# Product loads that wait for the tiles with their own rows, by a tile number that the chip works out

## The chip, the cores and the metric

One core of a Trainium2 chip. The metric is device microseconds of one execution of the whole program. Five engines work side by side, each with its own queue of instructions: TensorE (PE), VectorE (DVE), ScalarE (ACT), GpSimd (POOL) and SyncE (SP), which only issues transfers here. They wait for each other on semaphores.

## The reference

Sixteen batches of 128 tokens with 128 features pass through a cross-attention block and then a mixture of 16 experts, of which each token uses 3:

```python
x = x + _L0_xattn_ref(_layernorm(x), ctx_1024, Wq, Wk, Wv, Wo, bo)      # 8 heads of 64
x = x + _L0_ffn_ref(_layernorm(x), gate, W1, b1, W2, b2)

# _L0_ffn_ref
raw_gate = softmax(x @ gate)                     # 16 experts
_, topk_idx = top_k(raw_gate, 3)
gate_topk = mask * raw_gate / sum over the three
hidden = relu(x @ W1[e] + b1[e])                 # 128 -> 256, per expert
expert_out = hidden @ W2[e] + b2[e]              # 256 -> 128
out = sum over e of gate_topk[e] * expert_out[e]
```

## The kernel before, in words

The attention stage runs over the 16 batches in a software pipeline (`pipeline(step)`). For each batch it also picks the three experts of each token and scatters the token's row, with its gate and its destination, three times into `lists` in HBM, one region for each expert (GpSimd's indirect transfers, `list_k`, L524). VectorE keeps a running count of rows for each expert in `earlier` (two buffers in turn): `earlier` after batch b is the count of the batches before it, still spread over the partitions; a matmul with `ones` sums it.

The expert stage works on 63 tiles of 128 list rows, each tile of one expert (`TILES`). The tiles are numbered round by round: the first tile of every expert, then the second of every expert that has one, and so on. 48 tiles would do if every tile were full; what is not needed for real rows is spare tiles at the end of the numbering, which compute on zeros. The numbers 0 to 15 (`EARLY`) are given out after 11 batches (`taken` counts them for each expert), the rest after the last batch, by VectorE's chain `filled`, `tiles_i`, `tiles_f`, `ordered`, `ordered_rest`, `tile_at`, `tile_hot`, `table` between the tile steps 7 to 10.

A tile step (`tile_step(s)`) is spread over the engines and over several tiles. SyncE loads tile s (`load_tile`, L442) into a buffer of its own. TensorE transposes it (L1207), multiplies by `w1` (L1221), transposes the hidden rows (L1230) and multiplies by `w2` (L1214). VectorE adds the biases (`hid` L812, `y_sb` L806). ScalarE copies, applies the relu and multiplies by the gate (`yg`, L630, 16 buffers). GpSimd scatters the 128 result rows to `results` in HBM by their destinations (`scatter`, L565), and `y_out[s % 16]` counts 16 up when they have landed.

The end: `load_products` (L403) waits until every tile's scatter has landed, and then loads the products of two batches at a time, 384 KB each, in eight groups g = 0 to 7: the even groups on SyncE's queue, the odd ones on ScalarE's. VectorE adds the three products of each token to `x1` (L1112, three adds a group, each waiting for the one before), and SyncE stores each group (L468). In every queue these stand behind the whole tile loop.

Of the kernel before, what the change touches and what calls it, by code (L numbers as in the profile page):

```python
# [11 lines left out]
I32 = mybir.dt.int32  # L12
U32 = mybir.dt.uint32
BF16 = mybir.dt.bfloat16
ALU = mybir.AluOpType
ACT = mybir.ActivationFunctionType
AX_X = mybir.AxisListType.X

P = 128
LN_EPS = 1e-5  # L20
TOP_K = 3


def xattn_moe(nc, x, ctx_in, wq, wk, wv, wo, bo, gate, w1, b1, w2, b2, out):
    B, N, D = x.shape
# [40 lines left out]
    ROW = D + 2  # L66
    GATE, DEST = D, D + 1
    ROWS = 3
    assert TILES < NEVER and B * N // P <= P // 8 and H == 2 * P and E == B == 16
    assert N == P and D == P and B % GRP == 0 and NH == 2 * HC  # L70

# [3 lines left out]
    with ExitStack() as ctx:  # L75
        def sb(name, shape, dt=F32):
            return ctx.enter_context(nc.sbuf_tensor(name, shape, dt))
# [4 lines left out]
        def sem(name):  # L82
            return ctx.enter_context(nc.semaphore(name))
# [46 lines left out]
        e_inv = [sb(f"e_inv{p}", [P, 1]) for p in range(2)]  # L130
        chosen = [sb(f"chosen{p}", [P, TOP_K, E]) for p in range(2)]
        mask = [sb(f"mask{p}", [P, E], BF16) for p in range(2)]
        earlier = [sb(f"earlier{p}", [P, E], BF16) for p in range(2)]
        place = [sb(f"place{p}", [P, E]) for p in range(2)]
        placed = [sb(f"placed{p}", [P, TOP_K, E]) for p in range(2)]
        slot = [sb(f"slot{p}", [P, TOP_K], I32) for p in range(2)]
# [191 lines left out]
        fill_base_ready = sem("fill_base_ready")  # L328
        fill_at_ready = sem("fill_at_ready")
        hot_ready = sem("hot_ready")  # L330
        table_ready = sem("table_ready")
        t_full = sem("t_full")
        full_step = sem("full_step")
        full_hot_ready = sem("full_hot_ready")
        own_ready = sem("own_ready")
        t_taken = sem("t_taken")
        taken_ready = sem("taken_ready")
        t_tab_a = sem("t_tab_a")
        table_a_ready = sem("table_a_ready")
# [36 lines left out]
        def is_tile(s):  # L376
            return 0 <= s < TILES

        def landed(eng, b):

            if b >= ROWS:
                eng.wait_ge(listed[b % ROWS], 16 * TOP_K * (b // ROWS))

# [11 lines left out]
        def fin(g):  # L395
            return slice(g * FIN, (g + 1) * FIN)

        def load_products(eng, first):

            for j in bufs:  # L400
                eng.wait_ge(y_out[j], 16 * len(range(j, TILES, BUFS)))
            for g in range(first, NF, 2):
                eng.dma_start(prod_sb[:, fin(g), :, :],  # L403
                              results[g * FIN * N * TOP_K:(g + 1) * FIN * N * TOP_K, :].rearrange(
                                  "(b n k) d -> n b k d", b=FIN, k=TOP_K)).then_inc(y_in[g], 16)

        block = ctx.enter_context(nc.Block())

        @block.sync
        def _(sp):  # L410
            sp.dma_start(x_sb[:, grp(0), :], x_v[:, grp(0), :]).then_inc(x_in[0], 16)
            sp.dma_start(wk_sb[:, :], wk).then_inc(wk_in, 16)
            sp.dma_start(wq_sb[:, :], wq).then_inc(wq_in, 16)
            load_c(sp, 1, 1)
            for g in range(1, NG):
                sp.dma_start(x_sb[:, grp(g), :], x_v[:, grp(g), :]).then_inc(x_in[g], 16)
            sp.dma_start(wo_sb[:, :, :], wo.rearrange("(c p) d -> p c d", p=P)).then_inc(wo_in, 16)
            sp.dma_start(gate_sb[:, :], gate).then_inc(gate_in, 16)
            sp.dma_start(bo_sb[:, :], bo.rearrange("(a d) -> a d", a=1).to_broadcast([P, D])).then_inc(bo_in, 16)

            def step(i, p):

                if live(i + 2):
                    if is_step(i, 0):
                        sp.wait_ge(t_c0, 1)
                    else:
                        sp.wait_ge(t_xc, i + 1)
                    load_c(sp, i + 2, p)
                if live(i):

                    sp.dma_start(w1_sb[:, bass.ds(i, 1), :], w1[bass.ds(i, 1), :, :].rearrange("e p h -> p e h")).then_inc(w_in, 16)
                    sp.dma_start(w2_sb[:, bass.ds(i, 1), :, :],
                                 w2[bass.ds(i, 1), :, :].rearrange("e (c p) d -> p e c d", p=P)).then_inc(w_in, 16)
                if is_step(i, 3):

                    sp.dma_start(b1_sb[:, :, :], b1.rearrange("(a e) h -> a e h", a=1).to_broadcast([P, E, H])).then_inc(b12_in, 16)
                    sp.dma_start(b2_sb[:, :, :], b2.rearrange("(a e) d -> a e d", a=1).to_broadcast([P, E, D])).then_inc(b12_in, 16)

            pipeline(step)

            def load_tile(s):
                sp.dma_start(xt[s][:, :], lists[bass.ds(rows[s], P), :]).then_inc(xt_in[s % BUFS], 16)  # L442

            rows = [None] * TILES
            sp.wait_ge(table_a_ready, 1)
            for r in range(ROWS):
                sp.wait_ge(listed[r], 16 * TOP_K * len(range(r, SURE, ROWS)))
            load_rows(sp, rows, 0, 0, EARLY, SPARE - P)
            for s in range(EARLY - 1):
                load_tile(s)  # L450
            sp.wait_ge(t_v, B)
            load_tile(EARLY - 1)

            for r in range(ROWS):
                sp.wait_ge(listed[r], 16 * TOP_K * len(range(r, B, ROWS)))
            sp.wait_ge(filled_in, 16)
            sp.wait_ge(spare_in, 16)
            sp.wait_ge(table_ready, 1)
            for s in range(EARLY, TILES):
                if s % BUFS == 0:  # L460
                    load_rows(sp, rows, 0, s, BUFS, SPARE + (IDLE - 1) * P)

                sp.wait_ge(xt_in[s % BUFS], 16 * (s // BUFS))
                load_tile(s)
            load_products(sp, 0)
            for g in range(NF):
                sp.wait_ge(sum_ready, g + 1)
                sp.dma_start(out_v[:, fin(g), :], x1[:, fin(g), :]).then_inc(out_done, 16)  # L468
            sp.wait_ge(out_done, 16 * NF)

        @block.gpsimd
        def _(pool):
# [5 lines left out]
            nc.gpsimd.memset(before[:, :], 1.0).then_inc(cast_ready, 1)  # L478
            nc.gpsimd.memset(zero[:, :], 0.0).then_inc(zeroed, 1)
            nc.gpsimd.memset(ones[:, :], 1.0).then_inc(const_ready, 1)  # L480
            nc.gpsimd.memset(earlier[0][:, :], 0.0).then_inc(const_ready, 1)
            nc.gpsimd.iota(expert_i[:, :], [[1, E]], base=0, channel_multiplier=0).then_inc(cast_ready, 1)

            def rstd1_of(g):
# [108 lines left out]
        def _(act):  # L593
# [114 lines left out]
            bring_rows(B - 1)  # L708
            for s in range(7, TILES + LAG2):
                tile_step(s)  # L710
            load_products(act, 1)

        @block.vector
        def _(dve):
# [60 lines left out]
            def choose(b):  # L775

                p = b % 2
                dve.wait_ge(topf_done, b + 1)
                nc.vector.tensor_tensor(chosen[p][:, :, :], top_f[p][:, :, None].to_broadcast([P, TOP_K, E]),
                                        expert_f[:, None, :].to_broadcast([P, TOP_K, E]), ALU.is_equal).then_inc(chosen_done, 1)  # L780
                dve.wait_ge(chosen_done, b + 1)
                with nc.allow_low_precision(reason="zeros and ones"):
                    nc.vector.tensor_reduce(mask[p][:, :], chosen[p][:, :, :].rearrange("p k e -> p e k"), AX_X,
                                            ALU.add).then_inc(mask_done, 1)
                dve.wait_ge(mask_done, b + 1)
                nc.vector.tensor_tensor(earlier[1 - p][:, :], earlier[p][:, :], mask[p][:, :], ALU.add).then_inc(earlier_done, 1)

            def landed_before(b):

# [224 lines left out]
            def normalise_probs(b, p, g, exps, ready):  # L1014
# [49 lines left out]
            choose(B - 1)  # L1064
            dve.wait_ge(earlier_done, B)
            nc.vector.tensor_copy(earlier_p[:, :, :],
                                  earlier[B % 2][:, :, None].to_broadcast([P, E, P // PART])).then_inc(repeated, 1)
            tile_step(6)
            dve.wait_ge(t_cnt, 1)
            dve.wait_ge(fill_base_ready, 1)  # L1070
            places(B - 1, o_ps[:, E:2 * E])
            nc.vector.tensor_tensor(fill_at[:, :], o_ps[:, 3 * E:3 * E + 1], fill_base[:, :], ALU.add).then_inc(fill_at_ready, 1)
            nc.vector.tensor_scalar(filled[:, :], o_ps[:, 2 * E:3 * E], float(P - 1), None, ALU.add).then_inc(filled_done, 1)
            slots(B - 1)

            dve.wait_ge(filled_done, 1)
# [18 lines left out]
            for c in range(3):  # L1095
# [3 lines left out]
            dve.wait_ge(t_tab, 1)  # L1099
            nc.vector.tensor_copy(table[0:1, :, EARLY:TILES],  # L1100
                                  o_ps[0:1, 0:2 * REST].rearrange("p (a t) -> p a t", a=2)).then_inc(table_ready, 1)
            for s in range(11, EARLY):
                tile_step(s)
            dve.wait_ge(table_ready, 1)
            for s in range(EARLY, TILES + LAG2):
                tile_step(s)
# [12 lines left out]
        def _(pe):  # L1119
# [34 lines left out]
            def count(b, to):  # L1154

                pe.wait_ge(earlier_done, b + 1)
                nc.tensor.matmul(to, before[:, :], mask[b % 2][:, :], start=True, stop=False)
                nc.tensor.matmul(to, ones[:, :], earlier[b % 2][:, :], start=False, stop=True).then_inc(t_pre, 1)

            def scores(b):  # L1160
                pe.wait_ge(qT_ready, b + 1)
# [71 lines left out]
            def step(i, p):  # L1233
# [23 lines left out]
                    count(i - 3, o_ps[:, E:2 * E])  # L1257
                if is_step(i, SURE + 2):

                    nc.tensor.matmul(o_ps[:, 2 * E:3 * E], ones[:, :], earlier[SURE % 2][:, :], start=True, stop=True).then_inc(t_full, 1)  # L1260
                if live(i + 2):
                    transposes(i + 2, p)

# [51 lines left out]
            gate_logits(B - 1)  # L1315
            tile_step(6)
            count(B - 1, o_ps[:, E:2 * E])
            nc.tensor.matmul(o_ps[:, 2 * E:3 * E], ones[:, :], earlier[B % 2][:, :], start=True, stop=True)
            pe.wait_ge(repeated, 1)
            nc.tensor.matmul(o_ps[:, 3 * E:3 * E + 1], earlier_p[:, :, :].rearrange("p e r -> p (e r)"), ones[:, 0:1],  # L1320
                             start=True, stop=True).then_inc(t_cnt, 1)
# [35 lines left out]
```

## Time and profile before

| what | value |
|---|---|
| median of 3 runs | 251.26 us (250.8 to 253.2) |
| the profiled execution's own time | 253.17 us |
| its span, first to last instruction | 251.4 us |
| busy: TensorE, VectorE, ScalarE, GpSimd | 209.2, 176.1, 161.7, 140.0 us |
| product loads (L403) | 8, 384 KB each |
| stores (L468) | 8, 128 KB each |
| result scatters (L565) | 63, 0.96 us each on GpSimd, 2.2 us to landing |

The span is what the profiler sees of one execution; the execution's own time has 1.8 us more around it. Busy time counts neither waits nor the issue of transfers, and is an average over stages that have different limits.

### The profile page before, as it was taken

The numbers are of one execution on the slowest core, as the hardware profiler recorded it, in microseconds if no ns is written. First come the engines' busy times: TensorE is split into PE (matmuls) and PEld (weight loads), VectorE is DVE, ScalarE is ACT, GpSimd is POOL, SyncE is SP. The second block draws the span as 40 slices with busy tenths as digits, with TensorE's granted clock in tenths as the row PEclk, the third lists the DMA queues.
The fourth block names the chain that finished last, engine by engine and source line by source line (L and its number), as shares of the span: only waits on it lengthen the run. The fifth ranks groups of instructions, "written<-read, shape, count | busy, mean of one in ns | idle before, by whom it ended". The sixth has DMA issues, their size and how long they took to land.

```text
span 251.4 us, 6047 instructions
## 1 busy us (share of the span) xinstructions
PE 209.2 (83%) x1777; PEld 178.7 (71%) x1777; DVE 176.1 (70%) x688; ACT 161.7 (64%) x608; POOL 140.0 (56%) x184
## 2 busy tenths in 40 slices
PE   7889889999999999999966879999999999930000
PEld 6658778888988888988755768899999989820000
DVE  3388899898888898888995677555565556520096
ACT  5388678988888988888862445666666666630000
POOL 5302251554557655557547577777777777777100
PEclk9999999999999999999997999999999999985555
DMA  6930995112332212510126115467471111111595
GB/s 192 238 90 16 354 325 134 48 47 79 85 87 84 60 40 82 161 34 33 34 66 159 36 53 210 113 156 183 121 180 63 55 53 52 55 52 52 152 377 159
DMA packets 31711, 28.73 MB, mean 114 GB/s; under 512 B 4176, under 2 KB 29136, under 8 KB 31296
## 3 DMA queue, kind: packets, MB, share of 16 engines
q1 hardware_dynamic: 24672, 17.06, 24.8%
q0 software_dynamic: 3696, 8.40, 9.5%
q10 hardware_dynamic: 3312, 2.90, 3.9%
q8 instruction: 15, 0.25, 0.4%
q14 instruction: 16, 0.13, 0.2%
HBM read 17.90 MB, written 10.44 MB: 113 GB/s over the span
## 4 chain that ended last, share of the span: by engine, by line
PE 60%; DVE 17%; DMA 6%; POOL 6%; issue 4%; ACT 4%; SPq 1%; POOLq 0%; DVEq 0%
PE s_ps L1166 6%; PE o_ps L1194 5%; PE s_ps L1214 5%; PE q_ps L1221 5%; PE o_ps L1214 5%; PE q_ps L1129 4%; PE k_ps L1221 4%; PE oT_ps L1177 4%; PE k_ps L1129 4%; DVE x L1112 4%; PE v_ps L1144 4%; ACT prob L616 3%; POOL results L565 3%; DVE smax L744 2%; PE v_ps L1230 2%
## 5 line engine op out<-in xcount | busy, mean ns | idle before, releaser
L524 POOL DMA_INDIRECT lists<-xrow,slot x48 | 55.1, 1148 | 41.4 <-DVE xrow L772 28.3
L565 POOL DMA_INDIRECT results<-yg,xt x63 | 60.4, 958 | 19.1 <-issue 13.7
L616 ACT ACTIVATE prob<-s_ps,nmax 128x128 f32<-128x128 f32 x128 | 45.3, 371 | 12.9 <-DVE nmax L748 12.9
L630 ACT ACTIVATE yg<-y_sb,xt 128x128 f32<-128x128 f32 x63 | 25.3, 402 | 28.5 <-DVE y_sb L806 28.1
L744 DVE TENSOR_REDUCE smax<-s_ps 128x4 f32<-128x512 f32 x32 | 22.0, 688 | 7.5 <-PE s_ps L1166 7.5
L616 ACT ACTIVATION_READ_ACCUMULATOR prob<-s_ps,nmax 128x1 f32 x128 | 26.8, 209 | 0.0
L1214 PE MATMUL s_ps<-w_sb,hidT 128*128 x144 | 22.6, 279 | 0.7 <-DVE y_sb L806 0.5
L1019 DVE TENSOR_TENSOR prob<-prob,rsum 128x512 f32<-128x512 f32 x32 | 22.1, 692 | 1.1
L1112 DVE TENSOR_TENSOR x<-x,prod_sb 128x256 f32<-128x256 f32 x24 | 9.6, 423 | 16.6 <-DMA prod_sb<-results 16.0
L1214 PEld LDWEIGHTS s_ps<-w_sb,hidT 128*128 128x128 f32 x144 | 19.0, 192 | 1.7 <-issue 1.3
L540 POOL TENSOR_TENSOR rstd<-ve,neg_half 128x1 f32<-128x1 f32 x16 | 9.5, 596 | 18.7 <-DVE ve L926 18.4
L1221 PE MATMUL q_ps<-w_sb,xtT 128*128 x64 | 19.6, 390 | 0.0
L1129 PE MATMUL q_ps<-xcT,wq_sb 128*128 128x128 f32 x128 | 18.5, 288 | 0.4 <-ACT xcT L686 0.4
L1194 PE MATMUL o_ps<-wo_sb,oT 128*128 128x128 f32 x128 | 18.9, 292 | 0.0
L1166 PE MATMUL s_ps<-kT,qT 64*128 64x128 f32 x256 | 18.6, 285 | 0.0
L1221 PE MATMUL k_ps<-w_sb,xtT 128*128 x62 | 18.5, 381 | 0.0
L806 DVE TENSOR_TENSOR y_sb<-s_ps,b_sb 128x128 f32<-128x128 f32 x36 | 10.5, 291 | 11.3 <-PE s_ps L1214 10.4
L1177 PE MATMUL oT_ps<-probT,v 128*64 128x128 f32 x256 | 17.5, 279 | 0.4 <-ACT probT L668 0.4
L1129 PEld LDWEIGHTS q_ps<-xcT,wq_sb 128*128 128x128 f32 x128 | 15.5, 191 | 3.2 <-issue 3.0
L1166 PEld LDWEIGHTS s_ps<-kT,qT 64*128 64x128 f32 x256 | 15.5, 187 | 2.7 <-issue 2.7
L1129 PE MATMUL k_ps<-xcT,wk_sb 128*128 128x128 f32 x128 | 17.0, 276 | 0.4 <-DMA wk_sb<-in_L_xattn_Wk 0.4
L1214 PE MATMUL o_ps<-w_sb,hidT 128*128 x108 | 16.8, 279 | 0.4 <-ACT hidT L633 0.4
(175 smaller groups left out, 529.3 us busy)
## 6 DMA issues: line engine op xcount, KB each, us to landing
w_sb<-in_L_ffn_W SPq DMA_DIRECT2D x32, 128.0 KB, 2.5
xt<-lists SPq DMA_DIRECT2D x63, 65.0 KB, 2.0
b_sb<-in_L_ffn_b SPq DMA_DIRECT2D x1, 2048.0 KB, 9.5
prod_sb<-results SPq DMA_DIRECT2D x4, 384.0 KB, 6.6
prod_sb<-results ACTq DMA_DIRECT2D x4, 384.0 KB, 7.7
b_sb<-in_L_ffn_b SPq DMA_DIRECT2D x1, 1024.0 KB, 12.3
out<-x SPq DMA_DIRECT2D x8, 128.0 KB, 2.5
results<-yg,xt POOLq DMA_INDIRECT x63, 2.2
```

Of the source, the lines that this page charges most:

```text
L524: pool.indirect_dma_start(lists, bass.IndirectOffsetOnAxis(ap=slot[b % 2][:, k:k + 1], axis=0), xrow[b % ROWS][:, k, :], None).then_inc(li ...
L565: pool.indirect_dma_start(results, bass.IndirectOffsetOnAxis(ap=xt[s][:, DEST:DEST + 1].bitcast(I32), axis=0), yg[j][:, :], None).then_inc ...
L616: last = nc.scalar.activation(prob[p][:, g, c, :], s_ps[g][:, c, :], ACT.Exp, bias=nmax[p][:, g, c:c + 1], scale=SCALE, accum_out=psum_row ...
L630: nc.scalar.activation(yg[k % BUFS][:, :], y_sb[k % 2][:, :], ACT.Copy, scale=xt[k][:, GATE:GATE + 1]).then_inc(yg_ready, 1)
L744: nc.vector.tensor_reduce(smax[p][:, g, :], s_ps[g][:, :, :], AX_X, ALU.max).then_inc(smax_done, 1)
L1019: nc.vector.tensor_tensor(prob[p][:, g, :, :], prob[p][:, g, :, :], rsum[p][:, g, :, None].to_broadcast([P, HC, N]), ALU.mult).then_inc(re ...
L1129: last = nc.tensor.matmul(to[:, c, :], w[:, c * P:(c + 1) * P], xcT[p][:, which, :], start=True, stop=True)
L1166: last = nc.tensor.matmul(s_ps[g][:, c, :], qT[b % 2][part, c, :], kT[b % 2][part, c, :], start=True, stop=True)
L1177: last = nc.tensor.matmul(oT_ps[g * DH:(g + 1) * DH, c, :], v[b % 2][:, h], probT[b % 2][:, g, c, :], start=True, stop=True)
L1194: last = nc.tensor.matmul(o_ps[:, P:P + D], oT[b % 2][:, c, :], wo_sb[:, c, :], start=(c == 0), stop=(c == HC - 1))
L1214: last = nc.tensor.matmul(y_ps(k), hidT[k % 2][:, c, :], w2_sb[:, bass.ds(rows[k], 1), c, :].rearrange("p a d -> p (a d)"), start=(c == 0) ...
L1221: nc.tensor.matmul(h_ps[k % 2], xtT[k % 2][:, :], w1_sb[:, bass.ds(rows[k], 1), :].rearrange("p a h -> p (a h)"), start=True, stop=True).t ...
```

## The change

Each group's load gets its own wait. Rows go to the tiles in the order of the batches, so after 2(g + 1) batches the fullest expert has `most[g]` rows, and no expert's rows of those batches lie past its first `most_tiles[g]` tiles. The number of tiles that can hold such rows is the sum over the experts of max(min(`most_tiles`, the expert's tiles), `taken`): `last_tile[g]`. TensorE sums the counts after every second batch in one matmul (so `earlier` after an even number of batches is kept in a buffer of its own, `earlier_even`), VectorE works the number out between the tile steps 11 to 15, and turns it into three limits for the semaphores `y_out`: one for the buffers 0 to 7, one for 8 to 14, one for 15. SyncE loads the three limits of a group into registers, waits on all 16 semaphores for them, and issues the group's load. All eight loads are now on SyncE's queue, and the eight stores are on ScalarE's. The adds (L1112 before) are unchanged and stay behind VectorE's tile loop.

```diff
-        earlier = [sb(f"earlier{p}", [P, E], BF16) for p in range(2)]
+        earlier_even = sb("earlier_even", [P, B // 2 + 1, E], BF16)
+        earlier_odd = sb("earlier_odd", [P, E], BF16)
...
+        def earlier(b):
+
+            return earlier_odd[:, :] if b % 2 else earlier_even[:, b // 2, :]
...
-        def load_products(eng, first):
-
-            for j in bufs:
-                eng.wait_ge(y_out[j], 16 * len(range(j, TILES, BUFS)))
-            for g in range(first, NF, 2):
-                eng.dma_start(prod_sb[:, fin(g), :, :],
-                              results[g * FIN * N * TOP_K:(g + 1) * FIN * N * TOP_K, :].rearrange(
-                                  "(b n k) d -> n b k d", b=FIN, k=TOP_K)).then_inc(y_in[g], 16)
+        def load_product(eng, g):
+            eng.dma_start(prod_sb[:, fin(g), :, :],
+                          results[g * FIN * N * TOP_K:(g + 1) * FIN * N * TOP_K, :].rearrange(
+                              "(b n k) d -> n b k d", b=FIN, k=TOP_K)).then_inc(y_in[g], 16)
...
@@ SyncE, after its last tile load @@
-            load_products(sp, 0)
+            sp.wait_ge(limit_step, 12)
             for g in range(NF):
-                sp.wait_ge(sum_ready, g + 1)
-                sp.dma_start(out_v[:, fin(g), :], x1[:, fin(g), :]).then_inc(out_done, 16)
+                low = sp.value_load(limit[0:1, g, 0:1], min_val=16, max_val=16 * 4)
+                high = sp.value_load(limit[0:1, g, 1:2], min_val=16, max_val=16 * 4)
+                last = sp.value_load(limit[0:1, g, 2:3], min_val=16, max_val=16 * 3)
+                for j in bufs:
+                    sp.wait_ge(y_out[j], low if j < BUFS // 2 else high if j < BUFS - 1 else last)
+                load_product(sp, g)
+            for j in bufs:
+                sp.wait_ge(y_out[j], 16 * len(range(j, TILES, BUFS)))
             sp.wait_ge(out_done, 16 * NF)
@@ ScalarE, after its last tile step @@
-            load_products(act, 1)
+            for g in range(NF):
+                act.wait_ge(sum_ready, g + 1)
+                act.dma_start(out_v[:, fin(g), :], x1[:, fin(g), :]).then_inc(out_done, 16)
@@ VectorE, after tile step 6, ahead of slots(B - 1) @@
+            with nc.allow_low_precision(reason="whole numbers below 2 ** 24"):
+                nc.vector.tensor_reduce(most[:, :], o_ps[:, 2 * P:2 * P + NF * E].rearrange("p (g e) -> p g e", g=NF), AX_X,
+                                        ALU.max).then_inc(limit_step, 1)
             slots(B - 1)
@@ VectorE, tile steps 11 to 15 @@
-            for s in range(11, EARLY):
-                tile_step(s)
+            tile_step(11)
+            dve.wait_ge(limit_step, 1)
+            nc.vector.tensor_scalar(most[:, :], most[:, :], float(P - 1), None, ALU.add).then_inc(limit_step, 1)
+            dve.wait_ge(limit_step, 2)
+            nc.vector.tensor_scalar(most_tiles[:, :], most[:, :], P.bit_length() - 1, None, ALU.arith_shift_right).then_inc(limit_step, 1)
+            tile_step(12)
+            dve.wait_ge(limit_step, 3)
+            nc.vector.tensor_copy(most_f[:, :], most_tiles[:, :]).then_inc(limit_step, 1)
+            dve.wait_ge(limit_step, 4)
+            nc.vector.tensor_tensor(within[:, :, :], most_f[:, :, None].to_broadcast([P, NF, E]),
+                                    tiles_f[:, None, 0:E].to_broadcast([P, NF, E]), ALU.min).then_inc(limit_step, 1)
+            tile_step(13)
+            dve.wait_ge(limit_step, 5)
+            nc.vector.tensor_tensor(within_rest[:, :, :], within[:, :, :],
+                                    taken[:, None, 0:E].to_broadcast([P, NF, E]), ALU.max).then_inc(limit_step, 1)
+            dve.wait_ge(limit_step, 6)
+            nc.vector.tensor_reduce(last_tile[:, :], within_rest[:, :, :], AX_X, ALU.add).then_inc(limit_step, 1)
+            tile_step(14)
+            dve.wait_ge(limit_step, 7)
+
+            for a in range(3):
+                nc.vector.tensor_scalar(limit_i[:, :, a], last_tile[:, :], float((15, 7, 0)[a]), None, ALU.add).then_inc(limit_step, 1)
+            dve.wait_ge(limit_step, 10)
+            nc.vector.tensor_scalar(limit_s[:, :, 0:3], limit_i[:, :, 0:3], 4, None, ALU.arith_shift_right).then_inc(limit_step, 1)
+            tile_step(15)
+            dve.wait_ge(limit_step, 11)
+            nc.vector.tensor_scalar(limit[:, :, 0:3], limit_s[:, :, 0:3], 16.0, None, ALU.mult).then_inc(limit_step, 1)
@@ TensorE, after the last batch's count @@
+            nc.tensor.matmul(o_ps[:, 2 * P:2 * P + NF * E], ones[:, :], earlier_even[:, 1:, :].rearrange("p g e -> p (g e)"),
+                             start=True, stop=True)
```

The remaining lines of the diff name `earlier(b)` where they named `earlier[b % 2]`, and declare the new buffers.

## Rows read from the trace of the kernel before

**Rows 1.** The page: chain of work that ended last, share by engine.

```profile
PE 60%; DVE 17%; DMA 6%; POOL 6%; issue 4%; ACT 4%; SPq 1%; POOLq 0%; DVEq 0%
```

**Rows 2.** Two last stretches: length, busy us per engine (instructions), clock, DMA share, GB/s.

```profile
223.50:234.90 11.40, 0.00 (x0) 0.00 (x0) 0.00 (x0) 0.00 (x0) 7.66 (x8) 0.54 0.15 52
234.90:251.40 16.50, 0.00 (x0) 0.00 (x0) 9.58 (x24) 0.00 (x0) 0.00 (x0) 0.50 0.78 254
```

**Rows 3.** Timeline of GpSimd, scatters of tiles 55 and 62: start, us, what.

```profile
223.71 0.96 POOL L565 DMA_INDIRECT results<-yg,xt  x1 [0.30 <-ACT yg L630]
...
232.54 0.96 POOL L565 DMA_INDIRECT results<-yg,xt  x1 [0.31 <-issue]
```

**Rows 4.** Chain that ended last, in order of time, from 222 us: start, us.

```profile
232.54 2.24 DMA results<-yg,xt
234.79 0.03 SPq L401
...
234.85 0.03 SPq L401
...
234.92 4.04 DMA prod_sb<-results
...
248.75 0.43 DVE x L1112
```

**Rows 5.** Timeline of VectorE from 221.9 us: tile 62's bias, then all adds.

```profile
222.74 0.29 DVE L806 TENSOR_TENSOR y_sb<-o_ps,b_sb 128x128 f32<-128x128 f32 x1 [0.81 <-PE o_ps L1214]
239.05 10.13 DVE L1112 TENSOR_TENSOR x<-x,prod_sb 128x256 f32<-128x256 f32 x24 [16.02 <-DMA prod_sb<-results]
```

**Rows 6.** Register operations (TensorE 4 values a load, SyncE 16): ns min/median/max, first, last.

```profile
L371 PEldq TENSOR_LOAD <-table x16: 329/332/931, 131.4 to 214.3; - x16
L371 SPq TENSOR_LOAD <-table x4: 982/1086/1426, 126.5 to 178.5; - x4
L442 SPq FUSED_REGOPS  x63: 37/37/46, 127.7 to 187.2; - x63
```

**Rows 7.** Line L403, product loads: issue on SyncE (ns), all landings (us).

```profile
L403 SPq DMA_DIRECT2D prod_sb<-results x4: 387/466/827, 234.9 to 236.4; - x4
...
DMA to landing us min/median/max: 4.0/7.2/9.6
```

**Rows 8.** Timeline of two stretches with a scatter beside VectorE's two-operand multiply.

```profile
90.80 0.69 DVE L1019 TENSOR_TENSOR prob<-prob,rsum 128x512 f32<-128x512 f32 x1
90.90 1.50 POOL L524 DMA_INDIRECT lists<-xrow,slot  x1 [2.47 <-DVE xrow L772]
91.41 0.34 DVE L738 TENSOR_SCALAR xn<-x_sb,mv,rstd 128x128 f32<-128x128 f32 x1
...
121.12 1.04 POOL L524 DMA_INDIRECT lists<-xrow,slot  x1 [2.62 <-DVE xrow L772]
121.21 0.69 DVE L1019 TENSOR_TENSOR prob<-prob,rsum 128x512 f32<-128x512 f32 x1
```

**Rows 9.** Timeline from 140 us: the last batch's gates, its scatter, a tile step.

```profile
149.01 0.22 DVE L772 TENSOR_SCALAR xrow<-e_top,e_inv 128x3 f32<-128x3 f32 x1
...
152.98 0.96 POOL L524 DMA_INDIRECT lists<-xrow,slot  x1 [0.30 <-issue]
...
155.43 0.29 DVE L806 TENSOR_TENSOR y_sb<-s_ps,b_sb 128x128 f32<-128x128 f32 x1 [0.57 <-PE s_ps L1214]
```

**Rows 10.** Groups of VectorE by line and shape: busy us, mean ns.

```profile
L1087 DVE TENSOR_TENSOR ordered_rest<-ordered,taken 128x102 f32<-128x102 f32 x1 | 0.3, 256 | 0.0
```

**Rows 11.** Two stretches of 2 us, columns as in group 2.

```profile
134.00:136.00 2.00, 0.19 (x1) 0.19 (x2) 0.59 (x2) 0.00 (x0) 1.78 (x3) 0.90 0.80 191
136.00:138.00 2.00, 2.00 (x10) 1.76 (x10) 1.49 (x7) 0.53 (x2) 1.69 (x3) 0.50 0.62 157
```

**Rows 12.** Timeline of TensorE, 132 to 140 us: the same two matmuls.

```profile
136.43 1.06 PE L1221 MATMUL q_ps<-w_sb,xtT 128*128 x2
...
139.34 0.60 PE L1221 MATMUL k_ps<-w_sb,xtT 128*128 x2
```

More of the change, by code:

```diff
@@ L68, in xattn_moe @@
     ROWS = 3
+    assert TILES == 4 * BUFS - 1
     assert TILES < NEVER and B * N // P <= P // 8 and H == 2 * P and E == B == 16
@@ L132, in xattn_moe @@
         mask = [sb(f"mask{p}", [P, E], BF16) for p in range(2)]
-        earlier = [sb(f"earlier{p}", [P, E], BF16) for p in range(2)]
+        earlier_even = sb("earlier_even", [P, B // 2 + 1, E], BF16)
+        earlier_odd = sb("earlier_odd", [P, E], BF16)
+        most = sb("most", [P, NF], I32)
+        most_tiles = sb("most_tiles", [P, NF], I32)
+        most_f = sb("most_f", [P, NF])
+        within = sb("within", [P, NF, E])
+        within_rest = sb("within_rest", [P, NF, E])
+        last_tile = sb("last_tile", [P, NF])
+        limit_i = sb("limit_i", [P, NF, 4], I32)
+        limit_s = sb("limit_s", [P, NF, 4], I32)
+        limit = sb("limit", [P, NF, 4], I32)
         place = [sb(f"place{p}", [P, E]) for p in range(2)]
@@ L330, in xattn_moe @@
         hot_ready = sem("hot_ready")
+        limit_step = sem("limit_step")
         table_ready = sem("table_ready")
@@ L335, in xattn_moe @@
         own_ready = sem("own_ready")
-        t_taken = sem("t_taken")
         taken_ready = sem("taken_ready")
@@ L480, in _ @@
             nc.gpsimd.memset(ones[:, :], 1.0).then_inc(const_ready, 1)
-            nc.gpsimd.memset(earlier[0][:, :], 0.0).then_inc(const_ready, 1)
+            nc.gpsimd.memset(earlier_even[:, 0, :], 0.0).then_inc(const_ready, 1)
             nc.gpsimd.iota(expert_i[:, :], [[1, E]], base=0, channel_multiplier=0).then_inc(cast_ready, 1)
@@ L785, in choose @@
                 dve.wait_ge(mask_done, b + 1)
-                nc.vector.tensor_tensor(earlier[1 - p][:, :], earlier[p][:, :], mask[p][:, :], ALU.add).then_inc(earlier_done, 1)
+                nc.vector.tensor_tensor(earlier(b + 1), earlier(b), mask[p][:, :], ALU.add).then_inc(earlier_done, 1)
             def landed_before(b):
@@ L1066, in _ @@
             nc.vector.tensor_copy(earlier_p[:, :, :],
-                                  earlier[B % 2][:, :, None].to_broadcast([P, E, P // PART])).then_inc(repeated, 1)
+                                  earlier(B)[:, :, None].to_broadcast([P, E, P // PART])).then_inc(repeated, 1)
             tile_step(6)
@@ L1157, in count @@
                 nc.tensor.matmul(to, before[:, :], mask[b % 2][:, :], start=True, stop=False)
-                nc.tensor.matmul(to, ones[:, :], earlier[b % 2][:, :], start=False, stop=True).then_inc(t_pre, 1)
+                nc.tensor.matmul(to, ones[:, :], earlier(b), start=False, stop=True).then_inc(t_pre, 1)
             def scores(b):
@@ L1258, in step @@
                 if is_step(i, SURE + 2):
-                    nc.tensor.matmul(o_ps[:, 2 * E:3 * E], ones[:, :], earlier[SURE % 2][:, :], start=True, stop=True).then_inc(t_full, 1)
+                    nc.tensor.matmul(o_ps[:, 2 * E:3 * E], ones[:, :], earlier(SURE), start=True, stop=True).then_inc(t_full, 1)
                 if live(i + 2):
@@ L1317, in _ @@
             count(B - 1, o_ps[:, E:2 * E])
-            nc.tensor.matmul(o_ps[:, 2 * E:3 * E], ones[:, :], earlier[B % 2][:, :], start=True, stop=True)
+            nc.tensor.matmul(o_ps[:, 2 * E:3 * E], ones[:, :], earlier(B), start=True, stop=True)
+            nc.tensor.matmul(o_ps[:, 2 * P:2 * P + NF * E], ones[:, :], earlier_even[:, 1:, :].rearrange("p g e -> p (g e)"),
+                             start=True, stop=True)
             pe.wait_ge(repeated, 1)
```

## The prediction

> **What bounds the kernel now.** First the chain of work that ended last, by engine [rows 1]: TensorE holds most of the span, but that is an average over stages, and the change touches only the end. So next the busy time of each engine in the last two stretches [rows 2]. In 223.5 to 234.9 us TensorE, VectorE and ScalarE do nothing; GpSimd alone issues the last 8 scatters. In 234.9 to 251.4 us GpSimd is done too, and VectorE's 24 adds and the DMA engines are all that moves. These 28 us are a serial tail of three parts.
>
> GpSimd's own timeline gives the first part [rows 3]: tile 55's scatter starts at 223.71, tile 62's at 232.54, so (232.54 - 223.71) / 7 = 1.26 us from one to the next. VectorE added tile 62's bias at 222.74 [rows 5]: the scatters lag the computation by 9.5 us (232.54 - 223.03), so in the tile loop GpSimd is the bound and the others have that much slack. The chain in order of time gives the rest [rows 4]: the last scatter takes 2.24 us to land, the first load of products 4.04 us, then 24 adds run one behind another until 248.75 + 0.43 = 249.18, and the last store takes 2.22 us to the span's end. A group of three adds costs 10.13 / 8 = 1.27 us [rows 5].
>
> **What the waits become.** Inputs are fixed, so the reference's own formulas say how many rows each expert gets. After 2, 4, ... 16 batches the fullest expert has 92, 149, 214, 280, 384, 406, 459 and 508 rows: 1, 2, 2, 3, 3, 4, 4, 4 tiles. The experts need 56 tiles in all, laid out round by round. With the code's minimum, maximum and sum that makes 16, 32, 32, 48, 48, 56, 56 and 56 tiles to wait for. Loads 0 to 4 thus wait for tile 15, 31 or 47, whose scatters start no later than 223.71 - 8 x 1.26 = 213.6 us; loads 5, 6 and 7 wait for tile 55. The seven spare tiles after it no longer hold anything but the end.
>
> **What is removed.** The wait of all loads for tile 62. Loads 0 to 4 land before VectorE leaves its tile loop at 223.03 (213.6 + 2.24 + 4 us, and SyncE's pass through a group, below), so 15 adds start then, not at 239.05, and end at 223.03 + 5 x 1.27 = 229.4.
>
> **What is added on the path: SyncE, one group after another.** Loads 5, 6 and 7 are released together, but SyncE issues all eight alone, and ahead of each stand three register loads and 16 waits.
> - Register loads: one value each. TensorE reads 4 values in 332 ns, SyncE 16 in 1086 [rows 6]. I take 0.33 each, 1.0 us for three. A line through SyncE's minimum, 982, and TensorE's 332 gives 0.17 for one value, so 0.5 for three; if SyncE's price doesn't shrink with the count it is 3.3.
> - Waits already satisfied: SyncE passed two between 234.79 and 234.92, 0.065 us each [rows 4], so 16 take 1.04. The low end is 0.03 each (the time of the wait alone), 0.48. Waits on a register don't show; one more register operation of 37 ns with a like gap [rows 6] for each would add 1.2.
> - The issue of the load itself: 0.39 to 0.83, median 0.47 [rows 7].
>
> The sum is 1.0 + 1.04 + 0.47 = 2.5 us a group, from 0.5 + 0.48 + 0.39 = 1.4 to 3.3 + 1.04 + 0.83 = 5.2 with the dear loads; waits with an extra operation, at 3.7, lie between. I take the middle because one value is nearer to TensorE's four than to SyncE's sixteen.
>
> **What is added on the path: adds beside scatters.** Until now the adds ran when GpSimd was silent. Now 15 run from 223.03 on, beside the scatters of tiles 55 to 59. The nearest row is in the attention stage: a VectorE multiply of two SBUF operands started at 90.80, and the scatter that began at 90.90 took 1.50 us, 0.54 over the 0.96 of the quiet ones, about what was left of the multiply; at 121.12 the scatter began first, and took 1.04, while the multiply behind it kept its 0.69 [rows 8]. So a scatter that meets a running add waits for its rest: 0 to 0.42 (10.13 / 24 [rows 5]), on average 0.21. Tile 55's scatter, the one that counts, lands at 223.71 + 0.21 + 2.24 = 226.16. The seven behind it shift by at most 8 x 0.21 = 1.7: tile 62 lands at 234.78 + 1.7 = 236.5, which the sum below passes.
>
> **The sum.** Tile 55 releases the eighth wait; eight more take 0.5, so load 5 is issued at 226.7, load 6 at 229.2, load 7 at 231.7. A load alone takes 4.0 us (the minimum of the eight; 7.2 is the median when all fight) [rows 7], so load 7 lands at 235.7. VectorE's first add follows 0.09 later (239.05 after 234.92 + 4.04) [rows 4, 5]; it is waiting, since groups 5 and 6 are done 1.3 us after their loads. Three adds: 237.05. Store and end, 2.22: 239.3. Against 251.4 that is 12.1 us. With 1.4 a group and no hold the end is 236.8 (load 7 at 229.2); with 5.2 it is 244.7.
>
> **What hides beside other work.**
> - VectorE gets a reduction beside the last batch's bookkeeping and 11 small operations between tile steps 11 and 15. The nearest of like shape took 0.26 [rows 10]; 12 make at most 3.1 us. VectorE idles 0.57 in a tile step there [rows 9]; what two dependent operations overshoot is covered by the 9.5 us lag of the scatters. Without that lag it would be paid up to 3.1 us. The reduction also stands ahead of the last batch's slots, which end at 149.23, while GpSimd takes them up at 152.98 [rows 9]: 3.7 us of cover for 0.3.
> - Two of the new operations have two SBUF operands and can hold a scatter by 0.26 each [rows 8, 10]; GpSimd has no slack there, so 0 to 0.5, and I take 0: it is the same 0.26 operation that stood in the loop already.
> - TensorE gets one short matmul before the same slots, under their cover.
> - The eight stores move to ScalarE's queue, behind its last activation, long done; nothing stands behind them. SyncE's waits hold up only the later loads and the end, as its tile loads, the last near 187.2 us [rows 6], stand ahead of them.
>
> **The rivals.**
> *The adds and the scatters exclude each other.* If the add also had to wait for the whole scatter, only one add would fit in each gap between scatters, and it would stretch the period from 1.26 to 1.26 + 0.42 - 0.30 = 1.38. Ten adds would be done when the last scatter ends near 234.8, and 14 x 0.42 = 5.9 more would follow: 240.7 + 2.2 = 242.9. Against it: the multiply that started behind a scatter was not lengthened [rows 8].
> The Trainium skill (SBUF — State Buffer, Who interferes with whom) says that a VectorE instruction with two SBUF inputs contends with a GpSimd instruction that reads SBUF, and that whichever is second fully blocks until the first finishes; by that rule the end is this 242.9, not 239.3. The trace agrees for the scatter that comes second and disagrees for the multiply that comes second.
>
> *GpSimd finds no gap between adds.* Tile 55's scatter would be held until the 15 adds end, 229.3; it lands at 231.5, load 7 is issued at 237.05 and the end is 7.6 later, 244.7. Against it: at 90.90 the scatter got in after one multiply though other VectorE work followed at once [rows 8].
>
> *The limits come out larger than I count*, and loads 5 to 7 wait for tile 62 as before: load 5 at 234.9, load 7 at 239.9, end 247.5. For it: only that 508 rows stand close below 512.
>
> *Slower: TensorE's clock.* A hole in TensorE's work costs clock: in 134 to 136 us it was busy 0.19 of 2 us, in 136 to 138 the granted clock was 0.50, that is 1.2 instead of 2.4 GHz, and two matmuls took 1.06 instead of 0.60 [rows 11, 12]. If VectorE's new operations open such a hole at tiles 11 to 15 and the loop then runs on at the low clock, a tile, at most GpSimd's 1.26 at the full clock, becomes up to 1.26 x 1.06 / 0.60 = 2.23, 0.97 more. That eats the 9.5 us lag first; to turn 12.1 gained into 2.5 lost it needs (9.5 + 14.6) / 0.97 = 25 tiles. All 47 remaining tiles would give 239.3 + 45.6 - 9.5 = 275. Against it: the hole there was 1.8 us, and the added work has a cover of 0.57 a step.
>
> **How the numbers follow.** The profiled execution took 253.17 us for its span of 251.4; the runs' median is 251.26, so the gain of 12.1 goes against that: 239.2. Chances: the forecast 0.75 (its own range 236.7 to 244.6), exclusion 0.08 (242.8), no gap 0.05 (244.6), larger limits 0.06 (247.4), the clock 0.03 (275), nothing gained by some cause unseen 0.03. The range reaches from 236.4 (tile 55 unheld and all SyncE prices low) to 245; its upper end takes in the dear register loads, exclusion and no gap, and leaves out the larger limits and the clock. A measurement here tells a change from none at about 1%, 2.5 us: faster 0.95, same 0.02, slower 0.03.
>
> **What would show it.** Right: the product loads start in one after the last tile load, two near 196 and two near 216 us, and three after 226; VectorE's adds start at 223 in one run of 15; between loads 5, 6 and 7 some 2.5 us on SyncE; VectorE idle before groups 6 and 7; scatters beside adds of 1.0 to 1.4 us. Wrong: loads 5 to 7 starting at 235 (limits), scatters of 3 us (no gap), adds of 0.9 us (exclusion), a granted clock under 1.00 after 157 us, or less than 1.4 us between the last loads, which would put the end near the adds' own floor, 223.03 + 8 x 1.27 + 2.2 = 235.4.

## The result and the profile after

The changed kernel took 243.41 us (median of 4 runs, 242.52 to 244.75) against 252.23 for the kernel before (4 runs, 250.80 to 253.39): a ratio of 0.966, 95% interval 0.962 to 0.970. The forecast was 239.2, a gain of 12.1 us; 8.8 were gained. The profiled execution took 243.68 us, with a span of 241.9.

The page's chain of work that ended last, which answers to [rows 1], and two stretches of the tail (columns as in [rows 2]):

```profile
PE 67%; DVE 13%; ACT 5%; DMA 4%; issue 3%; SPq 2%; POOL 2%; DVEq 0%; POOLq 0%
```

```profile
222.50:232.50 10.00, 0.00 (x0) 0.00 (x0) 6.43 (x17) 0.00 (x0) 7.77 (x8) 0.55 0.72 209
232.50:241.90 9.40, 0.00 (x0) 0.00 (x0) 2.34 (x6) 0.00 (x0) 0.00 (x0) 0.50 0.23 77
```

VectorE's adds and GpSimd's scatters now stand in the same 10 us, where they stood one behind the other. But 9.4 us follow in which VectorE works for 2.3 us and, of the rest, only the DMA engines move anything. The timelines say what starts when. GpSimd, the scatters of tiles 54, 55, 59, 60 and 62 (answers to [rows 3]):

```profile
221.30 0.96 POOL L582 DMA_INDIRECT results<-yg,xt  x1 [0.30 <-issue]
222.56 0.95 POOL L582 DMA_INDIRECT results<-yg,xt  x1 [0.30 <-issue]
...
227.61 0.96 POOL L582 DMA_INDIRECT results<-yg,xt  x1 [0.30 <-issue]
228.87 1.08 POOL L582 DMA_INDIRECT results<-yg,xt  x1 [0.30 <-issue]
...
231.51 0.95 POOL L582 DMA_INDIRECT results<-yg,xt  x1 [0.30 <-issue]
```

VectorE, the 15 adds of groups 0 to 4 and then three groups that each wait for their load (answers to [rows 5]):

```profile
221.10 0.29 DVE L825 TENSOR_TENSOR y_sb<-o_ps,b_sb 128x128 f32<-128x128 f32 x1 [0.81 <-PE o_ps L1261]
221.31 6.41 DVE L1159 TENSOR_TENSOR x<-x,prod_sb 128x256 f32<-128x256 f32 x15
228.69 1.34 DVE L1159 TENSOR_TENSOR x<-x,prod_sb 128x256 f32<-128x256 f32 x3 [0.98 <-DMA prod_sb<-results]
232.28 1.34 DVE L1159 TENSOR_TENSOR x<-x,prod_sb 128x256 f32<-128x256 f32 x3 [2.25 <-DMA prod_sb<-results]
234.24 1.35 DVE L1159 TENSOR_TENSOR x<-x,prod_sb 128x256 f32<-128x256 f32 x3 [0.61 <-DMA prod_sb<-results]
```

The chain in order of time around the loads 5, 6 and 7 (answers to [rows 4]):

```profile
222.56 2.35 DMA results<-yg,xt
225.34 0.36 SPq L414
225.74 0.28 SPq L478
...
228.05 0.36 SPq L414
...
230.75 3.46 DMA prod_sb<-results
...
235.16 0.43 DVE x L1159
```

All of that goes as the prediction has it: tile 55 lands, the three loads go out 2.7 us apart, the last adds end at 235.59 (235.16 + 0.43). The last store has landed by 237.5, where SyncE's final wait ends. The span ends at 241.9, and the chain does not say why. SyncE's own waits name the last one, and blame TensorE for it (engine and line, waited for, total us, times, longest):

```profile
SPq L76 <- PEq L76: 4.2, 1, 4.2
```

TensorE had been done since 221. Each engine's queue closes with an instruction named DRAIN, behind all of the kernel's own work. The closing instructions of each engine's queue show whom all wait for; the columns are ns and then the start in us. Before, and after:

```profile
L75 POOLq DRAIN  x1: 19220/19220/19220, 223.5 to 223.5; - x1
...
L75 SPq DRAIN  x1: 7/7/7, 251.2 to 251.2; - x1
```

```profile
L76 PEldq DRAIN  x1: 520/520/520, 220.5 to 220.5; - x1
L76 POOLq DRAIN  x1: 19832/19832/19832, 221.9 to 221.9; - x1
L76 DVEq DRAIN  x1: 466/466/466, 235.2 to 235.2; - x1
...
L76 SPq DRAIN  x1: 7/7/7, 237.7 to 237.7; - x1
```

GpSimd's closing drain ended at 223.5 + 19.22 = 242.7 before, 9.2 us after its last scatter's row (232.54 + 0.96), and nothing waited for it, since the stores ended only at 251.2. After, it ends at 221.9 + 19.83 = 241.7, again 9.3 us after the last scatter's row (231.51 + 0.95), and SyncE, through at 237.7, waits until the span's end, 4.2 us. So the question for the experiments: does this drain set the end, and what sets the drain?

### The profile page after: what moved, and what is told of

It is laid out like the page before. It is cut to its first block, busy times and chain, and to the rows that moved or that the text cites. A ratio compares the mean times of both kernels' runs of the same rounds, so it can differ in the third digit from the quotient of the medians.

```text
span 241.9 us, 6189 instructions
## 1 busy us (share of the span) xinstructions
PE 209.5 (87%) x1778; PEld 179.9 (74%) x1778; DVE 178.0 (74%) x700; ACT 161.6 (67%) x608; POOL 140.1 (58%) x184
## 4 chain that ended last, share of the span: by engine, by line
PE 67%; DVE 13%; ACT 5%; DMA 4%; issue 3%; SPq 2%; POOL 2%; DVEq 0%; POOLq 0%
PE s_ps L1261 6%; PE o_ps L1241 6%; PE s_ps L1213 6%; PE q_ps L1268 6%; PE k_ps L1268 5%; PE o_ps L1261 5%; PE q_ps L1176 4%; ACT prob L633 4%; PE oT_ps L1224 4%; PE k_ps L1176 4%; PE v_ps L1191 4%; PE oT_ps L1277 3%; PE v_ps L1277 2%; PE q_ps L1198 2%; PE k_ps L1198 2%
## 5 line engine op out<-in xcount | busy, mean ns | idle before, releaser
L1241 PE MATMUL o_ps<-wo_sb,oT 128*128 128x128 f32 x128 | 19.8, 302 | 0.0
L1241 PEld LDWEIGHTS o_ps<-wo_sb,oT 128*128 128x128 f32 x128 | 17.0, 207 | 0.2
```

Of the source, the lines that this page charges most:

```text
L1241: last = nc.tensor.matmul(o_ps[:, P:P + D], oT[b % 2][:, c, :], wo_sb[:, c, :], start=(c == 0), stop=(c == HC - 1))
```

## The experiments

Theory D: the end is GpSimd's closing drain. Theory S, which is the prediction's: the end is SyncE's serial loads, the adds and the stores behind them. Tile 55's scatter starts between 221.6 and 223.9 us in all profiles but one, so spans are also compared from that start: 241.9 - 222.56 = 19.3 us in the changed kernel, 251.4 - 223.71 = 27.7 before.

**Constant waits.**

```diff
-                low = sp.value_load(limit[0:1, g, 0:1], ...)   # high, last alike
-                for j in bufs:
-                    sp.wait_ge(y_out[j], low if j < BUFS // 2 else high if j < BUFS - 1 else last)
+                tiles = (16, 32, 32, 48, 48, 56, 56, 56)[g]
+                for j in bufs:
+                    sp.wait_ge(y_out[j], 16 * len(range(j, tiles, BUFS)))
```

> The changed kernel with SyncE's waits on constants (16, 32, 32, 48, 48, 56, 56, 56 tiles, which is what the chip works out for these inputs) and no register loads between the product loads; VectorE still computes the limits. Theory D (GpSimd's closing drain sets the end: it ends 9.3 us after the last scatter in both traces, 242.7 before, 241.7 after): the loads 5 to 7 follow each other in about 0.9 us instead of 2.7, the last store lands near 234 to 235, and the span stays at 241.9 within 0.7, 0.966 of the kernel before. Theory S (SyncE's serial loads set the end): load 7 is issued 3.6 us earlier and the span falls to about 238.3, 0.952.

0.967 of the kernel before (0.960 to 0.974), 243.74 us: no gain over the change. The chain and the closing drains:

```profile
226.38 0.36 SPq L414
...
227.27 0.36 SPq L414
...
228.17 5.13 DMA prod_sb<-results
```

```profile
L76 POOLq DRAIN  x1: 19293/19293/19293, 223.1 to 223.1; - x1
...
L76 SPq DRAIN  x1: 7/7/7, 236.8 to 236.8; - x1
```

The loads are 0.9 us apart, SyncE is done earlier by the same measure and waits 5.8 us instead of 4.2, and the end stays 19.3 us after tile 55's scatter (242.6 - 223.34). SyncE's spacing was not what held the end. A second thing: load 7 now takes 5.13 us instead of 3.46. The three loads are under way together, at 360 GB/s between 229 and 233 us, and that they share the DMA engines is read from this rate. So 3.4 us of earlier issue (4.8 after tile 55's scatter instead of 8.2) brought 1.7 of earlier landing (9.96 after tile 55's scatter instead of 11.65).

**No scatters of the spare tiles.** The changed kernel leaves out the scatters of tiles 56 to 62, which write to spare rows only.

```diff
-            for s in range(2, TILES):
+            for s in range(2, 56):
                 scatter(s)
...
-                sp.wait_ge(y_out[j], 16 * len(range(j, TILES, BUFS)))
+                sp.wait_ge(y_out[j], 16 * len(range(j, 56, BUFS)))
```

> The changed kernel without the scatters of tiles 56 to 62, which hold only spare rows; the final wait is for 56 tiles. Theory D: GpSimd's drain ends near 232.8, so the last store, landed near 237.8, sets the end: span about 238.0, 0.950 of the kernel before. Theory S: SyncE's loads are issued as before, the span stays at 241.9 (0.966).

0.953 (0.946 to 0.959), 239.69 us. The drain ends at 212.7 + 18.52 = 231.2, SyncE at 236.7, and the span is 15.3 us from tile 55's scatter instead of 19.3:

```profile
L76 POOLq DRAIN  x1: 18518/18518/18518, 212.7 to 212.7; - x1
...
L76 SPq DRAIN  x1: 7/7/7, 236.7 to 236.7; - x1
```

That is theory D; S expected no change. With the drain out of the way the kernel gains what the prediction's sum said: 12.8 us (252.53 - 239.69) where 12.1 were forecast, and 15.3 us from tile 55's scatter to the end where the sum has 15.6 (239.3 - 223.71).

**Both.** The two edits together.

> Constant waits and no scatters of the spare tiles together. Theory D: neither the drain (232.8) nor the spacing of the loads holds the end; the adds of groups 5 to 7 run from about 228.7 to 232.7 and the span is about 235.2, 0.938 of the kernel before, 3 us less than without the spare scatters alone. Theory S: as with constant waits alone, 238.3 (0.952).

0.946 (0.940 to 0.952), 239.02 us. The order is D's, the size is not: 0.7 us less than without the spare scatters alone, where 3 were expected, with an interval that doesn't part the two. In the profiles it is 1.5 us (237.7 - 223.94 = 13.8 against 15.3 from tile 55's scatter). What was missed is the sharing of the first experiment: VectorE gets groups 6 and 7 together, and is the last to work.

```profile
223.70 6.35 DVE L1157 TENSOR_TENSOR x<-x,prod_sb 128x256 f32<-128x256 f32 x15
230.64 1.35 DVE L1157 TENSOR_TENSOR x<-x,prod_sb 128x256 f32<-128x256 f32 x3 [0.58 <-DMA prod_sb<-results]
232.72 2.60 DVE L1157 TENSOR_TENSOR x<-x,prod_sb 128x256 f32<-128x256 f32 x6 [0.74 <-DMA prod_sb<-results]
```

**The kernel before, without the scatters of the spare tiles.** The same edit of the range in the kernel before and in its `load_products`: all loads still wait together, now for tile 55.

> The kernel before without the scatters of tiles 56 to 62: all loads wait for tile 55, all else is as before. Theory D: the end of the kernel before is on the path from the last scatter over loads and adds, so it moves by 7 x 1.26 = 8.8 us to a span of about 242.6, 0.965 of the kernel before, as much as the whole change gives. If what the change gains comes from the early loads and adds of groups 0 to 4 instead, this kernel gains less than half of that, 0.983 or more.

0.964 (0.957 to 0.970), 242.94 us. One edit of two numbers brings what the whole change brings. Tile 55's scatter, the adds, and the closing drains:

```profile
223.02 0.96 POOL L565 DMA_INDIRECT results<-yg,xt  x1 [0.30 <-issue]
```

```profile
229.44 10.12 DVE L1112 TENSOR_TENSOR x<-x,prod_sb 128x256 f32<-128x256 f32 x24 [6.54 <-DMA prod_sb<-results]
```

```profile
L75 POOLq DRAIN  x1: 17417/17417/17417, 215.2 to 215.2; - x1
...
L75 SPq DRAIN  x1: 7/7/7, 241.6 to 241.6; - x1
```

The span is 18.8 us from tile 55's scatter (241.8 - 223.02) instead of 27.7: 8.9 less, for seven scatters of 1.26. The drain ends at 232.6, long before SyncE. So what the 7 spare scatters cost is paid once, either in the loads' wait (before) or in the drain (after). The early loads and adds show their worth only once the spare scatters are gone: 0.964 without them, 0.953 with them.

**GpSimd waits for its landings before the drain.**

```diff
             for s in range(2, TILES):
                 scatter(s)
+            for j in bufs:
+                pool.wait_ge(y_out[j], 16 * len(range(j, TILES, BUFS)))
```

> The changed kernel with one addition: after its last scatter GpSimd waits until all 63 have landed, and only then comes to its closing drain. Theory D1 (the drain is work of its own, done once GpSimd is through, about 83 ns for each indirect transfer it has issued: 9.25 us after 112 of them, 8.68 after 105 in the traces so far): the drain starts at the landing, some 1.3 us after the last scatter's row, and takes about 9.2 us itself, so the span grows by about 1.3 us against the last scatter. Theory D2 (the 9.2 us run in the background from the last scatter on, a latency of the transfers): the drain's end stays 9.2 us after the last scatter's row and its own row shrinks to about 7.9 us.

One run, 247.23 us, span 245.5. GpSimd's last scatter and its closing drain:

```profile
232.35 0.96 POOL L582 DMA_INDIRECT results<-yg,xt  x1 [0.30 <-issue]
```

```profile
L76 POOLq DRAIN  x1: 9222/9222/9222, 236.0 to 236.0; - x1
```

All scatters had landed, GpSimd had nothing left to do, and the drain took 9.22 us from its own start. So it is work (or a wait) of the drain itself and no latency of the last transfers: D1. It began later than expected, 2.7 us after the last scatter's row instead of 1.3. SyncE was through at 239.0 and waited 6.5 us for it, so the end moved with the drain.

**The adds shifted against the scatters.**

```diff
             dve.wait_ge(x1_done, B)
+            nc.vector.tensor_copy(shifted[:, :], o_ps[:, 0:3 * P]).then_inc(shift_step, 1)
+            dve.wait_ge(shift_step, 1)
```

> The changed kernel with one copy of 128x384 from PSUM ahead of VectorE's adds, so that the run of adds starts some 0.6 us later against the scatters. Theory H (a scatter that starts while a two-operand add runs waits for its rest, as the prediction took from the attention stage; in the changed kernel each scatter happened to start where an add did): scatters beside the 15 adds now take 1.0 to 1.38 us instead of 0.96 and the last one ends up to 1.5 us later. Theory N (adds don't hold scatters): all stay at 0.96, with one or two up to 1.1.

One run, 242.74 us. GpSimd's timeline beside the adds, which here run from 221.79 to 229.42:

```profile
221.69 0.96 POOL L584 DMA_INDIRECT results<-yg,xt  x1 [0.30 <-issue]
222.96 1.01 POOL L584 DMA_INDIRECT results<-yg,xt  x1 [0.30 <-issue]
224.27 0.96 POOL L584 DMA_INDIRECT results<-yg,xt  x1 [0.30 <-issue]
```

Only one scatter is longer, by 0.05. In size that is N's forecast (0.96, with one or two up to 1.1), and H's 1.0 to 1.38 for every scatter fell. In kind it lies between the two: a scatter that meets a running add is held, but only the first of a run. Adds follow each other in 0.424 us, three in 1.27, and a scatter takes 1.26 to the next; once one has been held, all that follow start within 0.11 us of an add's end. The other traces fit: the changed kernel's scatter at 228.87 began 0.18 into a fresh add (228.69) and took 1.08; in the run before this one the scatter at 223.15 took 1.12, the one at 229.62 took 1.16, and the rest 0.96. That the lock is due to the two near-equal periods is read from these times, and wasn't tried with an add of another length.

**Drains in the attention stage.**

```diff
                 if is_step(i, 2):
                     pair_constants()
+                if live(i - 4):
+                    nc.gpsimd.drain()
```

> The changed kernel with a drain on GpSimd at the end of each of the steps 4 to 15 of the attention pipeline, where GpSimd waits 2.5 us for the next rows anyway. 36 of the 112 indirect transfers are then drained early. Theory D1, with the count starting anew at each drain: the closing drain takes 76 x 83 ns = 6.3 us, it ends near 238.7, and the span is about 239.0, 0.955 of the kernel before. If the drain is a fixed time, or goes by all transfers of the program, the span stays at 241.9 (0.966) or grows by what the drains hold up.

0.968 (0.964 to 0.972), 244.51 us: no gain. The closing drain did shrink as expected:

```profile
L76 POOLq DRAIN  x1: 15806/15806/15806, 226.7 to 226.7; - x1
```

It ends at 242.5, and the last scatter's row at 235.32 + 0.96 = 236.28: 6.2 us, for 76 transfers since the last drain. But tile 55's scatter starts at 226.48, 3.9 us later than in the changed kernel, which eats the 3.0 us saved. The twelve drains of the attention stage:

```profile
L577 POOLq DRAIN  x12: 1072/2762/5666, 48.6 to 129.1; - x12
```

A drain's row starts while GpSimd still works on what stands ahead of it (the closing one at 226.7, with scatters until 236.28), so these times hold some of GpSimd's own work. Counted from the end of GpSimd's last row ahead of them, the drains end 0.3 to 2.5 us later. Most of the loss is at the last one: up to the scatter before it GpSimd is 0.5 us later than in the changed kernel (131.48 against 130.98), and its next row is 2.9 us later (134.86 against 131.94). At that point the changed kernel's GpSimd has no idle time and goes on at once; the edit put a drain there as after the other steps. Where the last 1.0 us was lost is not shown.

With the other traces, from the last scatter's row to the closing drain's end: 9.2 to 9.3 us after 112 indirect transfers (63 result scatters, 48 of list rows, one of filling), 8.6 to 8.7 after 105, 6.2 after 76. For the closing drains that is 83 ns for each transfer since the last drain, and next to nothing fixed. The drains after 3 transfers do not lie on that line, which would give them 0.25 us; what else they wait for stays open. Nor is it shown whether the price goes by the transfer or by its rows, as each scatter left out or drained early has 128.

**A version for any inputs.** GpSimd branches past the spare tiles, and SyncE loads its limits ahead.

```diff
-            for s in range(2, TILES):
+            for s in range(2, TILES_MIN):
                 scatter(s)
+            pool.wait_ge(limit_step, 13)
+            real = pool.value_load(real_i[0:1, 0:1], min_val=TILES_MIN, max_val=TILES)
+            for s in range(TILES_MIN, TILES):
+                with pool.If(real > s):
+                    scatter(s)
...
+            got = []
             for g in range(NF):
-                low = sp.value_load(limit[0:1, g, 0:1], ...)   # high, last alike
+                got.append(nc.values_load_multi_w_load_instructions(
+                    limit[0:1, g, 0:3], engines=[sp.engine], min_val=16, max_val=16 * 4)[1])
+            for g in range(NF):
+                low, high, last = got[g]
...
-            for j in bufs:
-                sp.wait_ge(y_out[j], 16 * len(range(j, TILES, BUFS)))
             sp.wait_ge(out_done, 16 * NF)
...
+            nc.vector.tensor_copy(real_i[:, :], last_tile[:, NF - 1:NF]).then_inc(limit_step, 1)
```

> The changed kernel made whole with what the runs showed, for any inputs: GpSimd loads the number of tiles with real rows (last_tile of the last group) and branches past the scatters of the tiles from 48 on that are spare; SyncE loads all 24 limits ahead of the first wait, three in one instruction, and doesn't wait for the spare tiles at the end. If the branches cost GpSimd's queue nothing: as with constant waits and no spare scatters, 239.0 us, 0.946 of the kernel before. If each of the 15 branches holds up a scatter by some 0.3 us, tile 55 is 2.4 us later and the kernel is at 0.955; if the last wait for real tiles is lost, worse.

0.943 (0.938 to 0.947), 238.47 us: the lowest median of all, and faster than the change; from both edits together (0.946) the intervals don't part it. Only these inputs were run. GpSimd's scatters of tiles 54 and 55 are 1.27 us apart with branches between them, and its drain is done at 233.3, SyncE at 236.4:

```profile
222.41 0.96 POOL L583 DMA_INDIRECT results<-yg,xt  x1 [0.30 <-ACT yg L653]
223.68 0.96 POOL L583 DMA_INDIRECT results<-yg,xt  x1 [0.30 <-issue]
```

```profile
L76 POOLq DRAIN  x1: 16001/16001/16001, 217.3 to 217.3; - x1
...
L76 SPq DRAIN  x1: 7/7/7, 236.4 to 236.4; - x1
```

## Why the prediction was right or wrong

**What bounds the kernel: right, with one row overlooked.** Scatters, loads, adds and stores were the serial tail. But "In 234.9 to 251.4 us GpSimd is done too" was read from busy time, which counts no drain: the row of GpSimd's closing drain was in that same trace, ending at 242.7, 3.4 us later than the end that the prediction worked out (239.3). The end was taken as the last store plus 2.22 us, without asking what each of the other queues still had to do.

**The step that failed: "Three adds: 237.05. Store and end, 2.22: 239.3."** In the trace the adds end at 235.59 and SyncE is through at 237.7, with tile 55's scatter 1.15 us earlier than in the trace of before; SyncE's path is thus 15.1 us from that scatter, where the prediction had 15.6 to the end. The end is 19.3 because of the drain. The experiments show it: without the spare scatters it is 15.3 us, and a drain that starts later moves the end with it. The step from the last store to the end of the program had no term for the drain. The sentence that the seven spare tiles "no longer hold anything but the end" and that tile 62's landing is passed by the sum named the right place, and priced it by the landing (2.24 us after the scatter's start) when the price was 0.96 + 9.2.

**The range: held by luck.** 243.4 us lies between 236.4 and 245. But the upper end was drawn for dear register loads, for adds and scatters that exclude each other, and for a GpSimd that finds no gap, and none of the three came. The drain stood in no term and in no rival.

**The waits: right.** The loads start at 188.6, 194.6, 197.4, 214.8, 217.7 and, for groups 5 to 7, behind tile 55. That larger limits might hold them back to tile 62 did not happen.

**SyncE, 2.5 us a group: right in the sum, by two errors that cancel.** The loads are 2.71 and 2.70 apart. The register loads on SyncE (ns min/median/max):

```profile
L478 SPq TENSOR_LOAD <-limit x8: 279/284/406, 186.4 to 228.5; - x8
L478 SPq FUSED_REGOPS  x8: 147/147/170, 186.7 to 228.9; - x8
L478 SPq SEQ_ASSERT  x8: 18/18/28, 186.9 to 229.1; - x8
```

Reading one value is 0.28, near the 0.33 taken; but each carries a check of its bounds, 0.15 + 0.02, and gaps, so three take 1.8 us (228.45 to 230.26) instead of 1.0. The 16 satisfied waits take 0.5 (230.26 to 230.75) instead of 1.04: two of them pass in each step of some 60 ns (the trace has 64 rows for the 128 waits of the eight groups). Load 7 takes 3.46 instead of 4.04, though load 6 is still under way when it is issued.

**Adds beside scatters, 0.21 each: too dear.** It is 0.05 to 0.20 once in a run of adds; scatter 62 ended 9.9 us after tile 55's start in the changed kernel, and 9.8 before. The rival in which the two exclude each other fell: 15 adds take 6.41 us beside scatters, 0.427 each, against 0.422 [rows 5]. The Trainium skill (SBUF — State Buffer, Who interferes with whom) has the ports that the two share as an exclusive lock, so that the second of the two blocks until the first finishes; the trace agrees in kind for a scatter that comes second (0.05 to 0.20 of an add's rest of 0.10 to 0.34), and disagrees for an add that comes second. That GpSimd finds no gap between adds fell too.

**VectorE's new operations: right.** The twelve take 2.7 us (3.1 were the bound), most between 154.9 and 160.6, and no scatter waits longer than its usual 0.30 us before it there; one takes 1.00 us instead of 0.96. The rival of the low clock fell with that: the granted clock was 1.00 from 150 to 215 us.

**The size.** 12.1 us forecast. In the profiles, from tile 55's scatter, 27.7 - 19.3 = 8.4 were gained (8.8 in the medians); the 3.7 that are missing are the 4.2 us that SyncE waits for the drain, less the 0.5 by which its own path was shorter than forecast.

## What to carry to other kernels

Before a tail is shortened, read where every queue ends, not only the chain: a closing drain that ends inside the tail is invisible until the tail is shorter than it. Here GpSimd's closing drain took 83 ns for each of the 76 to 112 indirect transfers since the last drain, and that behind the last of them. So the last transfer, needed or not, set a floor to the end, 6.2 to 9.3 us after it; work that nobody needs, such as scatters of spare tiles, costs there too. And loads made to follow each other more closely gained less than the spacing: 3.4 us of earlier issue brought 1.7 of earlier landing.

## What the hardware showed that was not expected

- GpSimd's closing drain: 9.2 to 9.3 us from the last scatter's row after 112 indirect transfers, 8.6 to 8.7 after 105, 6.2 after 76. When all 112 had landed before it began, it took 9.22 from its own start.
- The chain of waits put the drain's 4.2 us down to TensorE, which had ended 17 us earlier.
- A drain amid the work, after 3 transfers, ended 0.3 to 2.5 us after GpSimd's last row, where 83 ns each would be 0.25.
- One value with checked bounds costs SyncE 0.55 to 0.70 us (0.70 from 228.45 to 229.15, 0.55 from there to 229.70); a satisfied wait some 0.03.
